# A gap of 16 bytes between the 1 KB rows of the expert weights in SBUF

**Profile.** The page is one execution under the profiler, slowest core; times in us unless marked ns, Lnnn a source line. Parts: engine busy times, 40 slices in busy tenths (PEclk is TensorE's granted clock), DMA queues, the critical chain, the costliest instruction groups (busy, mean ns, idle before and its releaser), DMA issues.

```text
span 99.6 us, 2744 instructions
## 1 busy us (share of the span) xinstructions
PE 85.7 (86%) x867; PEld 76.5 (77%) x867; DVE 73.6 (74%) x236; ACT 68.7 (69%) x186; POOL 56.5 (57%) x79
## 2 busy tenths in 40 slices
PE   3999877898778895599999999999999999999900
PEld 3976546637547785379998999999999999999800
DVE  5365986999999899987878759559596687573710
ACT  2377899989999999925976855657857466635200
POOL 3970615388838879775047788158976061733150
PEclk9999999999999999958999999999999999999995
DMA  0999999999598229879449995599999961112011
GB/s 29 323 299 329 436 380 413 397 379 381 216 381 274 67 66 366 314 185 399 172 111 328 423 393 184 165 322 359 383 406 366 376 266 64 53 59 105 0 53 53
DMA packets 12593, 25.58 MB, mean 257 GB/s; under 512 B 1698, under 2 KB 6946, under 8 KB 12324
## 3 DMA queue, kind: packets, MB, share of 16 engines
q1 hardware_dynamic: 10994, 21.18, 58.7%
q0 software_dynamic: 1536, 4.23, 11.8%
q10 hardware_dynamic: 50, 0.00, 0.0%
HBM read 10.53 MB, written 4.23 MB: 148 GB/s over the span
## 4 chain that ended last, share of the span: by engine, by line
PE 49%; ACT 17%; DMA 9%; DVE 9%; SPq 7%; issue 4%; POOLq 1%; POOL 1%; ACTq 0%
DMA x_sb<-x 9%; PE ps_hid L1185 8%; PE ps_hid L1187 7%; PE ps_hid L1191 7%; PE ps_y L1214 7%; PE ps_y L1216 7%; PE ps_y L1222 7%; ACT probs L545 4%; ACT square L558 3%; PE ps_turn L1165 3%; ACT xc L587 3%; DVE wi_all L832 2%; DVE stats L762 2%; SPq L307 2%; SPq L301 2%
## 5 line engine op out<-in xcount | busy, mean ns | idle before, releaser
L454 POOL DMA_INDIRECT out<-wo,slot_rows x16 | 15.5, 971 | 14.2 <-DVE wo L878 7.9
L860 DVE SCALAR_TENSOR_TENSOR ps_hid<-ps_hid,bias_sel,xc 128x256 f32<-128x256 f32 (+1 forms) x36 | 15.2, 472 | 7.0 <-ACT xc L587 6.8
L439 POOL DMA_INDIRECT routed<-rows,place x16 | 17.2, 1073 | 5.7 <-issue 4.0
L587 ACT ACTIVATE xc<-ps_hid,bias_sel 128x256 f32<-128x256 f32 (+1 forms) x36 | 14.5, 459 | 7.9 <-PE ps_hid L1191 7.9
L1185 PE MATMUL ps_hid<-x2t_hi,wi_sel 128*128 128x256 f32 (+1 forms) x72 | 19.0, 296 | 0.0
L1187 PE MATMUL ps_hid<-x2t_hi,wi_sel 128*128 128x256 f32 (+1 forms) x72 | 18.3, 287 | 0.0
L1214 PE MATMUL ps_y<-wo_all,hid_hi 128*128 x64 | 16.0, 283 | 0.0
L1216 PE MATMUL ps_y<-wo_all,hid_hi 128*128 x64 | 15.7, 280 | 0.0
L1185 PEld LDWEIGHTS ps_hid<-x2t_hi,wi_sel 128*128 128x128 f32 x72 | 14.1, 196 | 0.7 <-issue 0.7
L1187 PEld LDWEIGHTS ps_hid<-x2t_hi,wi_sel 128*128 128x128 f32 x72 | 14.1, 196 | 0.0
L871 DVE TENSOR_TENSOR hid_lo<-ps_hid,hid_hi 128x512 fp32r<-128x512 f32 x16 | 11.0, 689 | 4.2 <-ACT hid_hi L596 4.0
(11 more groups left out here) (98 smaller groups left out, 176.4 us busy)
## 6 DMA issues: line engine op xcount, KB each, us to landing
wi_sel<-wi_all SPq DMA_DIRECT2D x18, 512.0 KB, 4.5
x_sb<-x SPq DMA_DIRECT2D x8, 256.0 KB, 7.3
ctx_t_sb<-ctx_t SPq DMA_DIRECT2D x8, 256.0 KB, 7.3
ctx_sb<-ctx SPq DMA_DIRECT2D x8, 256.0 KB, 8.6
slot_rows<-routed SPq DMA_DIRECT2D x7, 260.0 KB, 2.8
bias_sel<-act_bias SPq DMA_DIRECT2D x9, 132.0 KB, 4.6
wi<-w_in SPq DMA_DIRECT2D x1, 1024.0 KB, 7.7
wo<-w_out SPq DMA_DIRECT2D x1, 1024.0 KB, 11.1
```

Source lines behind the costliest of these rows:

```text
L439: pool.indirect_dma_start(routed, bass.IndirectOffsetOnAxis(ap=place[:, t:t + 1], axis=0), rows[:, t], None).then_inc(scattered[A.a], 16)
L454: pool.indirect_dma_start(out, bass.IndirectOffsetOnAxis(ap=ids, axis=0), out_sb[:, s % 2, t], None).then_inc(stored[s % 2], 16)
L587: last = act.activation(curve[:, q, c, toks_of(u)], hid_ps(u, q)[:, c], ACT.Gelu, bias=bias_sel[:, u % WI_BUFS, 2 * q + c:2 * q + c + 1])
L860: last = dve.scalar_tensor_tensor(out=hid_ps(u, q)[:, c], in0=hid_ps(u, q)[:, c], scalar=bias_sel[:, u % WI_BUFS, k:k + 1], in1=curve[:, q ...
```

**Timings so far.**

| what | value |
|---|---|
| time, median of 3 runs (lowest to highest) | 101.88 us (100.77 to 101.98) |
| profiled execution: its own time / its span | 101.35 us / 99.6 us |
| busy: PE (TensorE) | 85.7 us, 86% of the span |
| busy: DVE (VectorE), ACT (ScalarE), POOL (GpSimd) | 73.6, 68.7, 56.5 us |
| share of the chain that ended last: PE, ACT, DMA, DVE | 49%, 17%, 9%, 9% |
| bytes moved by DMA, mean rate | 25.58 MB, 257 GB/s |
| DMA packets | 12593, of which 6946 under 2 KB |

**Computes.**

```python
def reference(x, ctx, mask, Wg, W0a, b0a, W0b, b0b, W1a, b1a, W1b, b1b):
    # attention: scores of _layernorm(x) with ctx, masked softmax, readout of ctx
    x = x + xattn(_layernorm(x), ctx, mask)
    h = _layernorm(x)
    top = argmax(softmax(h @ Wg.T))
    out0 = gelu(h @ W0a.T + b0a) @ W0b.T + b0b      # expert 0
    out1 = relu(h @ W1a.T + b1a) @ W1b.T + b1b      # expert 1
    return x + where(top == 0, out0, out1)
```

**Patch.** In the table and in the three buffers each row of 256 weights (1024 bytes) is followed by four unused elements, so rows lie 1040 bytes apart. In a copy from `wi_all` to `wi_sel` a partition's share has four rows (two parts, two K chunks), which were 4096 bytes without a gap. All uses see the same shape as before, a view without the gap.

```diff
+GAP = 4
...
-        wi_all = sb("wi_all", [P, E, 2, 2, KC, GROUP], F32R)
-        wi_sel = sb("wi_sel", [P, WI_BUFS, 2, 2, KC, GROUP], F32R)
+        wi_all = sb("wi_all", [P, E, 2, 2, KC, GROUP + GAP], F32R)[:, :, :, :, :, 0:GROUP]
+        wi_sel = sb("wi_sel", [P, WI_BUFS, 2, 2, KC, GROUP + GAP], F32R)[:, :, :, :, :, 0:GROUP]
```

**Forecast.** The prediction took the chain through TensorE, busy without a gap through the expert products until about 90 us, as the bound. 101.88 us plus 0 to 0.6, likeliest 0.2, gave 102.1 us, range 100.8 to 103.9.

**Effect.** The kernel now needs 1.3% more time.

| | before | after |
|---|---|---|
| median of 20 runs each, timed together | 101.52 us | 102.53 us |
| ratio after/before, 95% interval | | 1.0126 [1.0083, 1.0169] |
| profiled execution: its own time / its span | 101.35 / 99.6 us | 101.32 / 99.6 us |

The profiled execution of the changed kernel happens to be the fastest of its 20, so its span shows none of the loss; what the change does to the transfers is in it all the same.

What follows compares the result with a forecast made beforehand.

Steps and rivals of the forecast that it cites:

- The copies get slower: 18 copies of chosen weights, 512 KB each: 2304 packets become 9216, up to 0.45 us more per copy (1.30 to 1.75 us).
- The writers of the table and TensorE notice nothing: ScalarE and VectorE writing strided table rows should cost nothing that shows; TensorE is touched only through the copies.
- the tight places: First-half weight copies for units 3 and 5 land 0.9 and 1.2 us before use; slower landings would show a few tenths.
- The sum: Whole kernel: 101.88 us plus 0 to 0.6, likeliest 0.2, giving 102.1 us.
- The way to a slower end: Full DMA stretches fall to some 250 GB/s, copies take 2.1 us, TensorE waits about 1 us at units 3, 5, 6: 105 us.

**Why the prediction was right in the time and wrong in the path.**

The forecast was 102.1 us (100.8 to 103.9); the measured time is 102.53 us, against 101.52 us for the kernel before, with a ratio of 1.0126 [1.0083, 1.0169]. The main cause is the splitting: each copy of chosen weights moves in 512 packets of 1 KB where it moved in 128 of 4 KB, which fill the 16 DMA engines 0.25 us longer. With the gap behind each 4 KB instead, so that a copy stays 128 packets, the kernel took 0.9966 [0.9917, 1.0015] of the time before. What the longer copies hold up is not the weights, as far as the runs show, but GpSimd's scatter of tiles 12 to 15, which uses the same engines. On that scatter hang the reload and the norm of slot 5, for which TensorE comes with almost no slack. This path is measured where the rows are split into 512 bytes; at the change's own 1 KB it is inferred.

- *The copies get slower, by up to 0.45 us each.* Right in kind, too large in size. SyncE's queue took 63.2% of the engines' span instead of 58.7%: 4.5 us over 18 copies, 0.25 us each. The bound had been taken from some 300 GB/s at the start of the span; in the stretches filled by copies the kernel after still moved 339 to 360 GB/s.
- *The writers of the table and TensorE notice nothing.* Right. ScalarE's writes took 1.03 us before and 1.04 after, VectorE's 1.21 in both, and the weight loads of TensorE's first product 196 ns in the mean in both.
- *Most of the added time is hidden; the tight places are the first copies for units 3 and 5, with about 1 us of slack.* This step failed. It followed the copies only to those who use the weights, and these landed 2.0 and 1.6 us before use even after the change. The step forgot that the scatters of rows and the reloads of slots use the same engines, and that the chain through them had almost no slack: before the change the transposes of slot 5 already took 0.69 us instead of 0.60, held by GpSimd's norm.
- *The sum, 0 to 0.6 us, likeliest 0.2.* Too small; the change cost 1.0 us by the medians, 1.3 by the ratio. That the time still lies in the range is in part luck: the range allowed for about 1 us less and 2 us more than the starting time, and that time, 101.88 us from three runs, lay 0.36 us above the median of twenty. At 512 bytes the forgotten path has the right size. There a copy's packets take 0.61 us longer than at 4 KB (means of 29.7 and 161.5 ns), so the four copies for units 3 and 4 make 2.4 us. With these four alone so split, the time from the last scatter to the reload grew from 4.4 to 6.7 us, and the kernel took 1.0213 [1.0124, 1.0302] of the time before, about 2.2 us more; with the other fourteen so split it took 1.0053 [0.9923, 1.0183]. By the same sum four copies at 0.25 us would make 1.0 us at 1 KB. That is an estimate, and no trace shows it.
- *The way to a slower end: copies take 2.1 us, TensorE waits for weights at units 3, 5 and 6, 105 us.* It did not come about. Even with rows of 512 bytes in all copies, where four runs took 103.95 to 106.86 us, TensorE did not wait for weights but for the normalized rows of slots 3 and 5, 0.92 and 1.58 us.

What is shown, and what is not. That the splitting costs, and not the addresses, is shown by the kernel whose copies stay whole. That splitting can cost through scatter, reload and norm of slot 5 is shown in the traces at 512 bytes: 6.7 us from the last scatter to the reload and 1.34 us of TensorE's waiting with units 3 and 4 split, 4.0 us and no wait with all others split.

At the change's own 1 KB the path stays open. The two ratios, 1.0089 [1.0039, 1.0138] with units 3 and 4 alone split and 0.9996 [0.9916, 1.0077] with the others, agree with it, but overlap, and the medians of all runs are alike, 102.06 and 102.04 us. With units 3 to 8 split, which include the same four copies, the ratio was only 1.0032 [0.9984, 1.0080]. The traces do not show the delay: slot 5 was reloaded at 62.45 us before the change, at 62.47 after it, and at 62.73 with whole copies. The profiled execution of the changed kernel is one without loss, and TensorE has no wait for GpSimd's norm in it. It had a granted clock of 0.72 of full speed in the mean from 42 to 48 us (1.2 GHz for a part of that stretch, 2.4 GHz for the rest), as before the change, and came to slot 5 just in time. The execution with units 3 and 4 split at 1 KB had the full 2.4 GHz there, came to slot 3 earlier, and waited 0.21 us at slot 5. That such differences decide from run to run how much of the delay shows is argued, not tested.

**What to carry to other kernels.**

Before padding an array that DMAs copy, count the runs that each copy falls into: the bytes stay, and the engines' time does not. Where a gap is needed, put it behind the largest run that a copy moves: behind each 4 KB it cost nothing here, behind each 1 KB 1.3%. Follow a slower transfer not only to its reader but to every other transfer in flight at that time, and ask which of those is on the path that sets the end. A chain that arrives "just in time" in the trace is a chain without slack, even where no wait is listed.

**What was not expected of the hardware.**

The packets' durations in SyncE's queue lie close to a line from 512 to 8192 bytes. Medians, in ns, from the packet records of all traces:

```
bytes   512   1024   2048   4096   8192
ns       27     46     84    159    309 to 313
```

That is some 8 ns for each packet plus 37 to 38 ns for each KB. A copy of 512 KB takes 128 x 159 / 16 = 1.27 us of 16 engines in packets of 4 KB, 1.47 us in 1 KB and 1.73 us in 512 bytes (by the means 1.29, 1.54 and 1.90 us). The 1 KB packets of gapped rows, which start 1040 bytes apart, have the same 46 ns as the aligned ones of the loads of x.

The Trainium skill, in "DMA: Bandwidth & Descriptors", section "Why small descriptors are slow (HBM only)", says that "SBUF↔SBUF transfers don't suffer this penalty", and gives a remote copy in 128-byte packets that still reaches 78% of the most its link can do. The copies here run from SBUF to SBUF and did lose. The same 4 KB took 159 ns in one packet and 184 ns in four, and the stretch from 54 to 60 us fell from 404 to 360 GB/s; in 512-byte packets the rate per engine was 74% of that at 4 KB. For these copies the measurement decides. The same section also names a small fixed overhead per packet, and the line above agrees that there is one, of about 8 ns.
